# Attention heads 0 and 1 built from on-chip parts, and another division of the q/k split among the engines

## The diff under test

In layers 0 and 1 the factor of the scores is multiplied into the q weights by ScalarE before the first matmul, and TensorE waits for that. ScalarE then writes the high part alone from PSUM; VectorE forms the rest from PSUM and the high part in one operation; ScalarE makes the middle part, one chunk behind. The whole float32 q and k is no longer kept in these layers. In layer 2 (rope) the operations stay as they were. In all three layers the rest has four buffers instead of two, and GpSimd issues the first bias strip after its first chunk instead of at the end.

The parts live through the attention block. The rows of heads 0 and 1 are copied out of them, eight rows to a copy, 24 copies a head: for head 0 in the projection block, k by SyncE's queue and most of q by ScalarE's; for head 1 at the start of the attention block, k by SyncE and q by ScalarE. The other heads go via memory as before, but the parts are stored in four stores instead of sixteen: two by SyncE after the first half, two by GpSimd after the second. Before reading head 2 SyncE waits for those stores.

```diff
--- before
+++ after
@@ qkv_stage
     nc, d = net.nc, net.d
     rope = k == 2
     biased = k == 1
-    w_in, parts_out = net.sig("w_in"), [net.sig(f"parts{w}_out") for w in range(2)]
+    w_in = net.sig("w_in")
+    rest_made, q_scaled = net.sig("rest_made"), net.sig("q_scaled")
     qk_ready, qk_copied = net.sig("qk_ready"), net.sig("qk_copied")
     mid_ready, lo_ready, v_mm = net.sig("mid_ready"), net.sig("lo_ready"), net.sig("v_mm")
     v_ready, rot_ready = net.sig("v_ready"), net.sig("rot_ready")
@@ -431,9 +432,10 @@
     cos_done, turned, high_ready = net.sig("cos_done"), net.sig("qk_turned"), net.sig("high_ready")
     with ExitStack() as ctx:
         w, n_in = weights.w, weights.loads
-        qk = net.sb(ctx, f"qk{k}", [P, 2, B * S])
-        parts = net.sb(ctx, f"parts{k}", [P, PARTS, 2, B * S], BF16)
-        rest = net.sb(ctx, f"rest{k}", [P, 2, S])
+        if rope:
+            qk = net.sb(ctx, f"qk{k}", [P, 2, B * S])
+        parts = buffers.parts
+        rest = net.sb(ctx, f"rest{k}", [P, 4, S])
         qk_ps = net.ps(ctx, f"qk_ps{k}", 4)
         v_ps = net.ps(ctx, f"v_ps{k}", 2)
         if biased:
@@ -444,23 +446,17 @@
             with_cos = net.sb(ctx, "qk_with_cos", [P, 2, S])
             rot_ps = net.ps(ctx, "rot_ps", 2)
         block = ctx.enter_context(nc.Block())
-        n_out = 2 * B
         q_scale = -float(HD) ** -0.5
         NI = 2 * B
 
         @block.sync
         def _(sp):
-            for i in range(NI):
-                ch = slice(i // 2 * S, (i // 2 + 1) * S)
-                scr = (d["q_scr"], d["k_scr"])[i % 2].rearrange("n c t -> c n t")
-                w = i // B
-                sp.wait_ge(mid_ready.sem, mid_ready.at(i + 1))
-                sp.dma_start(scr[:, 0:2, ch], parts[:, 0:2, i % 2, ch]).then_inc(parts_out[w].sem, 16)
-                sp.wait_ge(lo_ready.sem, lo_ready.at(i + 1))
-                sp.dma_start(scr[:, 2, ch], parts[:, 2, i % 2, ch]).then_inc(parts_out[w].sem, 16)
-            for w in range(2):
-                sp.wait_ge(parts_out[w].sem, parts_out[w].at(16 * n_out))
-            buffers.load_q(sp, 0, 1)
+            sp.wait_ge(lo_ready.sem, lo_ready.at(B))
+            buffers.copy_rows(sp, 0, "k", 0, range(6))
+            buffers.copy_rows(sp, 0, "q", 0, range(2))
+            buffers.store_parts(sp, 0)
+            sp.wait_ge(lo_ready.sem, lo_ready.at(NI))
+            buffers.copy_rows(sp, 0, "k", 1, range(6))
 
         def rotate(pe, i):
             pe.wait_ge(qk_copied.sem, qk_copied.at(i + 1))
@@ -472,6 +468,8 @@
         @block.tensor
         def _(pe):
             pe.wait_ge(w_in.sem, w_in.at(16 * n_in))
+            if not rope:
+                pe.wait_ge(q_scaled.sem, q_scaled.at(1))
             def v_of(g):
                 if g >= 2:
                     pe.wait_ge(v_ready.sem, v_ready.at(g - 1))
@@ -484,7 +482,10 @@
             for i in range(NI):
                 ch = slice(i // 2 * S, (i // 2 + 1) * S)
                 if i >= 4:
-                    pe.wait_ge(qk_copied.sem, qk_copied.at(i - 3))
+                    if rope:
+                        pe.wait_ge(qk_copied.sem, qk_copied.at(i - 3))
+                    else:
+                        pe.wait_ge(rest_made.sem, rest_made.at(i - 3))
                 pe.matmul(qk_ps[:, i % 4, :], w[:, i % 2, :], net.xnT[:, ch], start=True, stop=True).then_inc(qk_ready.sem, 1)
                 if rope and i >= 1:
                     rotate(pe, i - 1)
@@ -502,41 +503,56 @@
                 ac.wait_ge(turned.sem, turned.at(i + 1))
                 ac.copy(parts[:, 0, i % 2, ch], qk[:, i % 2, ch]).then_inc(high_ready.sem, 1)
 
-            if biased:
-                net.act.link(ac, ac.mul(b_qk[:, 0:1], b_qk[:, 0:1], q_scale))
+            def middle_part(i):
+                ch = slice(i // 2 * S, (i // 2 + 1) * S)
+                ac.wait_ge(rest_made.sem, rest_made.at(i + 1))
+                ac.copy(parts[:, 1, i % 2, ch], rest[:, i % 4, :]).then_inc(mid_ready.sem, 1)
+
+            if not rope:
+                if biased:
+                    ac.mul(b_qk[:, 0:1], b_qk[:, 0:1], q_scale)
+                ac.mul(w[:, 0, :], w[:, 0, :], q_scale).then_inc(q_scaled.sem, 1)
+                ac.wait_ge(q_scaled.sem, q_scaled.at(1))
             for i in range(NI):
                 ch = slice(i // 2 * S, (i // 2 + 1) * S)
                 ac.wait_ge(qk_ready.sem, qk_ready.at(i + 1))
-                bias = b_qk[:, i % 2:i % 2 + 1] if biased else 0.0
-                scale = 1.0 if i % 2 else q_scale
-                ins = ac.activation(qk[:, i % 2, ch], qk_ps[:, i % 4, :], ACT.Identity, bias=bias, scale=scale)
-                if not rope:
-                    ins = ac.activation(parts[:, 0, i % 2, ch], qk_ps[:, i % 4, :], ACT.Identity, bias=bias, scale=scale)
-                ins.then_inc(qk_copied.sem, 1)
-                if rope and i >= 2:
-                    high_part(i - 2)
+                if rope:
+                    ac.activation(qk[:, i % 2, ch], qk_ps[:, i % 4, :], ACT.Identity,
+                                  scale=1.0 if i % 2 else q_scale).then_inc(qk_copied.sem, 1)
+                    if i >= 2:
+                        high_part(i - 2)
+                else:
+                    bias = b_qk[:, i % 2:i % 2 + 1] if biased else 0.0
+                    ac.activation(parts[:, 0, i % 2, ch], qk_ps[:, i % 4, :], ACT.Identity, bias=bias).then_inc(qk_copied.sem, 1)
+                    if i >= 1:
+                        middle_part(i - 1)
             if rope:
                 high_part(NI - 2)
                 high_part(NI - 1)
-            ac.wait_ge(parts_out[0].sem, parts_out[0].at(16 * n_out))
-            buffers.load_q(ac, 0, 0)
-            buffers.load_k(ac, 0, 0)
-            ac.wait_ge(parts_out[1].sem, parts_out[1].at(16 * n_out))
-            buffers.load_k(ac, 0, 1)
+            else:
+                middle_part(NI - 1)
+            ac.wait_ge(lo_ready.sem, lo_ready.at(B))
+            buffers.copy_rows(ac, 0, "q", 0, range(2, 6))
+            ac.wait_ge(lo_ready.sem, lo_ready.at(NI))
+            buffers.copy_rows(ac, 0, "q", 1, range(6))
 
         @block.vector
         def _(ve):
             def split(i):
 
                 ch = slice(i // 2 * S, (i // 2 + 1) * S)
+                if i >= 4:
+                    ve.wait_ge(lo_ready.sem, lo_ready.at(i - 3))
+                high = parts[:, 0, i % 2, ch]
                 if rope:
                     ve.wait_ge(high_ready.sem, high_ready.at(i + 1))
+                    net.dve.link(ve, ve.tensor_tensor(rest[:, i % 4, :], qk[:, i % 2, ch], high, ALU.subtract))
+                    ve.tensor_copy(parts[:, 1, i % 2, ch], rest[:, i % 4, :]).then_inc(mid_ready.sem, 1)
                 else:
                     ve.wait_ge(qk_copied.sem, qk_copied.at(i + 1))
-                if i >= 2:
-                    ve.wait_ge(lo_ready.sem, lo_ready.at(i - 1))
-                net.dve.link(ve, ve.tensor_tensor(rest[:, i % 2, :], qk[:, i % 2, ch], parts[:, 0, i % 2, ch], ALU.subtract))
-                ve.tensor_copy(parts[:, 1, i % 2, ch], rest[:, i % 2, :]).then_inc(mid_ready.sem, 1)
+                    bias = b_qk[:, i % 2:i % 2 + 1] if biased else 0.0
+                    ve.scalar_tensor_tensor(out=rest[:, i % 4, :], in0=qk_ps[:, i % 4, :], scalar=bias, in1=high,
+                                            op0=ALU.add, op1=ALU.subtract).then_inc(rest_made.sem, 1)
 
             def turn(i):
                 ch = slice(i // 2 * S, (i // 2 + 1) * S)
@@ -578,12 +594,15 @@
             def low_part(i):
                 ch = slice(i // 2 * S, (i // 2 + 1) * S)
                 po.wait_ge(mid_ready.sem, mid_ready.at(i + 1))
-                po.tensor_tensor(parts[:, 2, i % 2, ch], rest[:, i % 2, :], parts[:, 1, i % 2, ch],
+                po.tensor_tensor(parts[:, 2, i % 2, ch], rest[:, i % 4, :], parts[:, 1, i % 2, ch],
                                  ALU.subtract).then_inc(lo_ready.sem, 1)
 
             if rope:
                 po.wait_ge(w_in.sem, w_in.at(16 * n_in))
             for i in range(NI):
+                if i == 1:
+                    po.wait_ge(line.line_out.sem, line.line_out.at(16 * 4))
+                    buffers.load_strip(po, 0)
                 if rope:
                     ch = slice(i // 2 * S, (i // 2 + 1) * S)
                     po.wait_ge(qk_copied.sem, qk_copied.at(i + 1))
@@ -597,12 +616,12 @@
             if rope:
                 low_part(NI - 2)
                 low_part(NI - 1)
-            po.wait_ge(line.line_out.sem, line.line_out.at(16 * 4))
-            buffers.load_strip(po, 0)
+            po.wait_ge(lo_ready.sem, lo_ready.at(NI))
+            buffers.store_parts(po, 1)
 
...
@@ -627,7 +646,8 @@
     v_staged, zeroed = net.sig("v_staged"), net.sig("max_zeroed")
     qk_in, strip_in, parts_in = buffers.qk_in, buffers.strip_in, buffers.parts_in
     max_in = [net.sig(f"max{u}_in") for u in range(2)]
-    QK_DMAS = 12
+    QK_DMAS, COPIES = 12, 24
```

(37 more changed lines are left out.)

## What the kernel has to compute

```python
qkv = x @ w_qkv.T (+ bias in layer 1)
q, k, v = split into 16 heads of 8
q, k = q * cos + rotate_half(q) * sin, likewise k      # layer 2 alone
scores = q @ k.T * 8 ** -0.5 + position_bias[head]     # bucket table, or slopes
out = softmax(scores) @ v
return out @ w_proj.T (+ bias)
```

## The kernel as it stood

| what | value |
|---|---|
| median of three runs | 1589.32 us |
| the profiled execution | 1589.9 us |
| its span in the profile | 1588.1 us |
| TensorE busy (matmul) | 1252.1 us, 79% |
| VectorE busy | 1069.9 us, 67% |
| ScalarE busy | 785.8 us, 49% |
| GpSimd busy | 386.5 us, 24% |
| granted TensorE clock, mean | 0.862 of full speed |

### Its profile

One profiled execution on the slowest core, in us unless ns is written; L12 is line 12 of the kernel. 1 busy time (PEld: TensorE's weight loads), 2 busy tenths in 40 slices (PEclk: granted clock), 3 DMA queues, 4 the chain that ended last, 5 costly groups with the idle time before them and its releaser, 6 DMA issues. The chain is left out here.

```text
span 1588.1 us, 49016 instructions
## 1 busy us (share of the span) xinstructions
PE 1252.1 (79%) x19683; PEld 788.8 (50%) x19683; DVE 1069.9 (67%) x3488; ACT 785.8 (49%) x1377; POOL 386.5 (24%) x624
## 2 busy tenths in 40 slices
PE   4699999656999996999358999986487797469993
PEld 2144444431444444789232444454356784346993
DVE  5688887576788875335677888853464466765685
ACT  4166666650566666436422666666464455252233
POOL 3211111142111111535351111101123004016343
PEclk9599999865999997999675999997797797569997
DMA  3322221323222213021222222205122000031313
GB/s 99 114 79 78 79 80 38 129 64 120 76 80 80 82 39 117 31 80 37 85 96 93 81 84 83 79 9 34 26 99 56 3 0 2 1 135 41 90 33 90
DMA packets 81369, 108.08 MB, mean 68 GB/s; under 512 B 28922, under 2 KB 63418, under 8 KB 80032
## 3 DMA queue, kind: packets, MB, share of 16 engines
q1 hardware_dynamic: 59179, 62.02, 12.4%
q0 software_dynamic: 17744, 40.81, 9.3%
q10 hardware_dynamic: 4261, 2.72, 0.6%
HBM read 82.78 MB, written 24.71 MB: 68 GB/s over the span
## 5 line engine op out<-in xcount | busy, mean ns | idle before, releaser
L848 DVE CUSTOM_DVE_ANT_0 biased_scores<-scores_ps,bias_strip 128x512 f32<-128x512 f32 x768 | 498.6, 688 | 117.0 <-PE scores_ps L730 92.4
L821 ACT ACTIVATE probs_t<-scores_t_ps 128x1024 f32<-128x1024 f32 x384 | 392.8, 1023 | 173.4 <-PE scores_t_ps L782 173.1
L730 PE MATMUL scores_ps<-k_split,q_split 48*128 48x512 bf16 x768 | 282.8, 418 | 35.9 <-DMA q_split<-q_scr 21.1
L738 PE MATMUL scores_t_ps<-q_split,k_split 51*128 51x512 bf16 x768 | 252.1, 396 | 0.0
L801 PE MATMUL out_t_ps<-probs_t,v_head 128*32 128x128 f32 x6144 | 243.3, 274 | 0.1
L782 PE MATMUL scores_t_ps<-bias_rows,flip 96*32 96x512 bf16 (+14 forms) x3072 | 221.0, 360 | 0.0
L801 PEld LDWEIGHTS out_t_ps<-probs_t,v_head 128*32 128x32 f32 x6144 | 177.9, 110 | 49.3 <-issue 1.0
L730 PEld LDWEIGHTS scores_ps<-k_split,q_split 48*128 48x128 bf16 x768 | 67.4, 94 | 204.9 <-DVE neg_max L848 109.6
L261 POOL TENSOR_TENSOR x_res<-x_res,y_sub 128x512 f32<-128x512 f32 x32 | 40.8, 1276 | 251.3 <-ACT y_sub L236 251.3
L1033 POOL DMA_DIRECT2D bias_rows<-bias_parts_scr x48 | 33.2, 692 | 276.2 <-PE scores_t_ps L782 276.2
L782 PEld LDWEIGHTS scores_t_ps<-bias_rows,flip 96*32 96x32 bf16 x3072 | 46.6, 94 | 105.8 <-issue 105.8
(11 more groups left out here) (340 smaller groups left out, 2207.4 us busy)
## 6 DMA issues: line engine op xcount, KB each, us to landing
bias_strip<-bias_scr POOLq DMA_DIRECT2D x48, 448.0 KB, 3.8
bias_rows<-bias_parts_scr POOLq DMA_DIRECT2D x48, 186.0 KB, 5.2
slots<-in_slot_fill SPq DMA_DIRECT2D x2, 2405.0 KB, 14.2
q_split<-q_scr SPq DMA_DIRECT2D x93, 48.0 KB
k_split<-k_scr SPq DMA_DIRECT2D x90, 48.0 KB
q_scr<-parts SPq DMA_DIRECT2D x12, 256.0 KB, 2.2
k_scr<-parts SPq DMA_DIRECT2D x12, 256.0 KB, 2.8
paths<-in_fir SPq DMA_DIRECT2D x3, 1024.0 KB, 7.3
```

The costliest lines, as they stand in the source:

```text
L730: pe.matmul(s_ps[:, w, :], qs[u][rows, y * P:(y + 1) * P], ks[u][rows, y // TB * S:(y // TB + 1) * S], start=True, stop=True).then_inc(sco ...
L738: pe.matmul(st_ps[:, 2 * (g % 2) + w, :], ks[u][rows, y * P:(y + 1) * P], qs[u][rows, y // TB * S:(y // TB + 1) * S], start=True, stop=Fal ...
L821: ac.activation(probs[:, j % 2, kt, :, :], st_ps[:, 2 * (g % 2):2 * (g % 2) + 2, :], ACT.Exp, scale=-1.0).then_inc(probs_made.sem, 1)
L848: ve.tensor_tensor_reduce(out=biased[:, w, :], in0=s_ps[:, w, :], in1=reversed_row(strip[u], last), scale=1.0, scalar=3e38, op0=ALU.add, o ...
```

## On the chip

New time over old: 1.0065, so slower.

The changed kernel takes 1598.84 us (median of four runs, 1598.31 to 1598.87) against 1588.38 us for the kernel before beside it: ratio 1.0065, 95% interval 1.0051 to 1.0078. It is slower, where a gain of some 15 us was forecast. The profiled execution took 1598.86 us, its span is 1597.0 us (1588.1 before).

What follows compares the result with a forecast made beforehand. No engine was taken as the limit at the hand-over to the first scores, but the trip through memory; 2 x (3 + 3) + 4 = 16 us, less 1 to 2 us, gave 1574.5 us, between 1567 and 1582.

Steps and rivals of the forecast that it cites:

- The chunk pace: Projections of layers 0 and 1: without VectorE's cast GpSimd's 1.15 to 1.35 us a chunk sets the pace, not 1.95.
- the 5 us: Layers 0 and 1: eight chunks at the faster pace give some 5 us a layer.
- the 2 us: Layers 0 and 1: scaled weights, the later middle part and the strip's issue on GpSimd take about 2 us a layer.
- the tail: Last low part to first score: 6.2 us instead of 10.6, gaining about 3 us in layers 0 and 1, 4 in layer 2.
- The 6.2: After the last low part: six copies on each of two queues take 4.1 us, landing 2.1.
- the price of the stores: Layers 0 and 1: eight copies and two large stores ahead of SyncE's last six copies, one to two us of lateness.
- the 1 to 2 us set aside for barriers and crowded queues: Whole kernel: 1 to 2 us taken off the summed gain of 16 us.
- later heads would be loaded in time: Attention block: later heads are loaded as before, with SyncE done early enough, so the gain should stay.
- The sentence for the other side: Large stores delay the last copies and head 2's loads: some 6 us more waiting a layer, about 1596 us; slower 0.04.
- its 18: The other side's added waiting over three layers, stated as some 6 us more in each.
- the 6 us forecast for the chunks: Layers 0 and 1: the chunk gain left after deductions, 3 us for each of the two layers.

## Looking back

### Why the prediction was wrong

**The main cause.** The four large stores put 3.1 MB on the DMA engines at the very moment when the last copies of head 0 are issued. In layer 0 the engines are busy to a share of 1.0 at 340 to 380 GB/s from 42 to 48 us. Five of the last six copies on SyncE's queue take 1.4 to 2.0 us to issue instead of 0.69, and the first score comes 15.4 us after the last low part (the third of the bfloat16 parts, for which the last copies wait), where it took 10.6 with the whole trip through memory. So the forecast gain was not lost off the critical path: it was turned into a wait for transfers on that path. With the stores moved away from that moment (the second half's into the attention block, the first half's ahead of the first copies) the first score came 9.6, 9.3 and 6.1 us after the last low part instead of 15.4, 15.2 and 10.6, and the ratio to the kernel before fell from 1.0065 to 1.0022.

From the first q matmul to the first bias matmul of head 0 the three layers together gained 9.7 us in the chunks, lost 10.6 us between the last low part and the first score, and lost 6.9 us between the first score and the first bias matmul. That is 7.9 of the 8.9 us between the two profiled executions.

**The chunk pace was right, and better than forecast.** Some 5 us for each of layers 0 and 1 were expected from forming the rest (what the high part leaves) in one operation without VectorE's cast, and 2 of them were taken off again. From the first q matmul to the end of the last low part layer 0 went from 19.3 to 14.7 us and layer 1 from 19.9 to 14.7; layer 2, with rope, kept its 35.2. So the 5 us were right and the 2 us too much: the scaled weights cost about 0.5 us at the start of layers 0 and 1. No run took this part of the change apart, so that the missing cast made the gain is argued and not shown. It fits that in layer 0 VectorE was busy for 1.97 of the 2.00 us from 36 to 38 us before, and GpSimd for 2.00 of them after.

**The step that failed first is the tail,** the time from the last low part to the first score. The forecast was six issues of 0.69 us and a landing of 2.1, so 6.2 us, with one to two us more in layers 0 and 1 for two stores in SyncE's queue, and nothing more in layer 2. The 6.2 is right where no store is in the way: with the second half's stores moved, layer 2 took 6.1 (4.5 until the last copy was issued, and 1.6 for the landing). What failed is the price of the stores. In layer 0 SyncE's six copies began 3.75 us after the last low part, their issues took 9.1 us instead of 4.1, and the landing 2.6. GpSimd's two stores had no term beyond the 1 to 2 us set aside for barriers and crowded queues in all; moving them alone gave back 4.7, 4.5 and 4.6 us in the three layers. Moving SyncE's two ahead of the copies gave back only 1.1 and 1.4 more in layers 0 and 1, since the first copies then ran beside these stores and the last six still began 3.95 us late in layer 0. The sum had the stores as a matter of queue order, and most of what they cost came through the DMA engines that all queues share.

The Trainium skill states that sharing in "Trainium Kernel Development and Optimization", Key Constraints: transfers issued by Sync, Scalar and GpSimd run on the same 16 DMA engines, and a further queue saves issue time alone. The runs agree: 4.5 to 4.7 us of the tail hung on stores that no queue of the copies carried.

**The second step that failed is that later heads would be loaded in time.** Before its first bias matmul TensorE needs the rows that carry the row maxima of head 0's scores, and SyncE issues them behind the loads of head 2. From the first score to the first bias matmul the changed kernel takes 20.5, 22.3 and 23.0 us instead of 19.6 in each layer, 6.9 us in all, and 7.5 us of waits for these rows account for it: without them the three stretches would be 19.3, 19.3 and 19.8 us. Head 1 needs 24 copies now where it needed twelve loads, and SyncE reaches the end of head 2's loads after those rows are ready (391.32 against 389.58 us in layer 1). With head 1 read from memory the waits fell to 4.7 us and the ratio to 1.0034. The order in SyncE's queue is not the whole of it: with the rows issued at once by ScalarE the waits stayed at 7.5 us. With six loads of head 2 given to GpSimd the waits were gone, but TensorE waited up to 2.2 us for head 1's copies, and the time stayed (1.0063). Nor were the DMA engines as a whole full: while these rows were awaited, the mean share was 0.15 to 0.19 in the three layers. Why the rows land late stays open; that they stand in line before a few of the engines was not shown.

**An earlier start is given back at the next head.** With all four stores moved, the first score comes 5.6, 5.6 and 3.5 us earlier after the first q matmul than before the change, yet the first bias matmul comes 0.7 us earlier, 0.1 us later and 2.9 us later. The second half's stores then run beside the copies of head 1, which hold TensorE up by 3.6 to 4.6 us, and the maxima's rows follow with 1.9 to 2.5. With the rows issued by ScalarE as well the kernel was level with the kernel before (1.0009, 0.9995 to 1.0024). No variant of the changed kernel was free of such waits: each edit changed which transfer TensorE waits for.

**The sentence for the other side** came near the time: large stores that delay the last copies and head 2's loads, some 6 us more waiting in each layer and a time of 1596 us, against 1598.84 measured. It had the stores and the last copies right. The added waits, in the tail and behind it, were 5.8, 8.2 and 3.6 us, 17.6 in all, near its 18; but what came late behind the first score were the maxima's rows, and its 1596 does not follow from its own terms, since 18 less the 6 us forecast for the chunks would make about 1601. So the nearness of the time is partly chance. It was given a chance of 0.04, and the trace of before held a reason for more: while the parts were being stored the engines were 0.51 to 0.60 busy at 175 to 199 GB/s, which is 330 to 340 GB/s at a share of 1.0. By that estimate 3.1 MB in lumps had to fill the engines for some 9 us, and the diff puts them next to the last low part.

### What to carry to other kernels

When small transfers that an engine waits for replace a trip through memory, ask what else is on the DMA engines at that moment, on any queue: count its bytes, divide by the GB/s that the trace shows at a share of 1.0, and put that beside the wait. Here the 1.6 MB of the second half's stores at 340 GB/s make an estimate of 4.6 us, and moving them gave back 4.5 to 4.7. Stores that trickle out while the data is being made may cost the path less than few large ones at its end; no run here kept the sixteen small stores beside the copies, so this is a guess. Before a saved wait is priced, list all transfers that the next stage needs soon after; if one of them comes late, an earlier start is given back a little later.

### What the runs showed of the hardware

A copy of eight rows of 2 KB is cheap to issue (0.62 to 0.73 us where nothing large is under way) and poor in using the engines. With all four stores moved away from the end of the projections, from 40 to 46 us of layer 0 nothing but such copies was under way on two queues:

```profile
40.00:42.00 2.00, 0.00 (x0) 0.00 (x0) 0.00 (x0) 0.00 (x0) 0.00 (x0) 1.00 0.46 48
42.00:44.00 2.00, 0.00 (x0) 0.00 (x0) 0.00 (x0) 0.00 (x0) 0.00 (x0) 0.80 0.48 49
44.00:46.00 2.00, 0.00 (x0) 0.00 (x0) 0.00 (x0) 0.00 (x0) 0.00 (x0) 0.50 0.46 48
```

They move 48 GB/s at a mean share of 0.46 to 0.48, so about 100 GB/s at a share of 1.0 (an estimate), where the stores move 340 to 380. The Trainium skill, "DMA: Bandwidth & Descriptors", section "Why a DMA increments its semaphore by 16 and not by 1", says that a transfer is spread over the largest number of engines, up to 16, that divides the slowest dimension on both sides; for eight rows that is eight of 16. The trace agrees with half of the engines being busy: six to eight packets are under way at a time for 5.6 of these 6 us, where it was 16 or 17 for 5.4 of the 6 us in which the stores filled the engines. No run here shows which engines they are.

Where large stores are under way, the queue of the issuing engine slows too: in the changed kernel one issue took 0.62 us at 52.46 and 2.01 us at 47.90 in the same layer, with the same kind of copy. The slow issues outlast the full engines a little: the one begun at 49.95 took 1.77 us, though the mean share was 0.38 from 50 to 52 us. So a queue's issue time is not a constant to multiply with.
